# Multiplicative factorisation on one Trainium2 core: four chunks in rotation, three PSUM pairs, one update per pair of groups, a channel sum in 64x64 tiles

**Trace summary.** One profiled execution on the slowest core, in us unless ns is written; L12 is line 12 of the kernel. 1 busy time (PEld: TensorE's weight loads), 2 busy tenths in 40 slices (PEclk: granted clock), 3 DMA queues, 4 the chain that ended last, 5 costly groups with the idle time before them and its releaser, 6 DMA issues. The chain is left out here.

```text
span 6491.8 us, 228345 instructions
## 1 busy us (share of the span) xinstructions
PE 5992.2 (92%) x96819; PEld 3494.0 (54%) x96819; DVE 5290.4 (81%) x8009; ACT 3756.2 (58%) x5658; POOL 4722.1 (73%) x3268
## 2 busy tenths in 40 slices
PE   6999999999599999989999998999999999998898
PEld 3444444444355556555565555555565665565344
DVE  5676676766688888888888888888888888888677
ACT  3545555554266666656666655666665666665676
POOL 2444444444188888888888888888888888888577
PEclk9999999999799999999999999999999999999899
DMA  1111111111100000010000010000001000000322
GB/s 35 43 56 45 49 48 53 48 49 42 46 3 3 3 3 3 3 46 3 3 3 3 3 36 13 3 3 3 3 3 46 3 3 3 3 3 12 100 80 64
DMA packets 115659, 157.63 MB, mean 24 GB/s; under 512 B 30513, under 2 KB 79953, under 8 KB 114769
## 3 DMA queue, kind: packets, MB, share of 16 engines
q1 hardware_dynamic: 114768, 144.37, 7.8%
HBM read 53.67 MB, written 52.79 MB: 16 GB/s over the span
## 5 line engine op out<-in xcount | busy, mean ns | idle before, releaser
L323 ACT ACTIVATE nn_yy<-nn_P 128x612 f32<-128x612 f32 x1200 | 817.0, 681 | 1612.7 <-DVE nn_P L379 1594.6
L445 PE MATMUL nn_P<-nn_hh,fw_w 64*64 64x256 f16 x38400 | 1530.9, 273 | 216.4 <-DVE nn_nl L390 107.4
L291 POOL TENSOR_TENSOR nn_hf<-nn_hf,nn_sr 128x512 f32<-128x512 f32 (+1 forms) x800 | 1439.8, 1820 | 155.1 <-DVE nn_sr L412 155.1
L302 POOL TENSOR_TENSOR nn_hl<-nn_hf,nn_hh 128x512 f16<-128x512 f32 (+1 forms) x768 | 1266.9, 1650 | 312.4 <-ACT nn_hh L335 304.1
L445 PEld LDWEIGHTS nn_P<-nn_hh,fw_w 64*64 64x64 f16 x38400 | 1017.5, 106 | 831.1 <-issue 661.9
L452 PE MATMUL nn_P<-nn_nh,nn_w 64*64 64x512 f16 x19200 | 1316.1, 379 | 77.3 <-DVE nn_nl L390 8.8
L379 DVE SCALAR_TENSOR_TENSOR nn_P<-nn_P,nn_xs 128x612 f32<-128x612 f32 x1200 | 960.9, 801 | 229.0 <-PE nn_P L445 205.2
L385 DVE TENSOR_TENSOR nn_P<-nn_P,nn_nh 128x612 f32<-128x612 f32 x1200 | 960.6, 801 | 212.4 <-ACT nn_nh L328 206.0
L445 PE MATMUL nn_P<-nn_hl,fw_w 64*64 64x256 f16 x19200 | 992.7, 270 | 5.1 <-issue 4.7
L390 DVE SCALAR_TENSOR_TENSOR nn_nl<-nn_P,nn_nh 128x612 f16<-128x612 f32 x1200 | 952.8, 794 | 34.4
L328 ACT ACTIVATE nn_nh<-nn_yy 128x612 f16<-128x612 f32 x1200 | 856.2, 714 | 37.9
(11 more groups left out here) (225 smaller groups left out, 7757.5 us busy)
## 6 DMA issues: line engine op xcount, KB each, us to landing
xn_scratch<-at_xb SPq DMA_DIRECT2D x128, 114.8 KB
nn_xs<-xn_scratch SPq DMA_DIRECT2D x48, 306.0 KB, 3.0
at_x<-in_x SPq DMA_DIRECT2D x32, 384.0 KB, 3.8
x_scratch<-at_x SPq DMA_DIRECT2D x64, 192.0 KB, 2.1
h_scratch<-nn_hf SPq DMA_DIRECT2D x48, 256.0 KB, 2.9
ml_xt<-x_scratch SPq DMA_DIRECT2D x32, 384.0 KB, 4.2
ml_ht<-h_scratch SPq DMA_DIRECT2D x128, 96.0 KB
out<-ml_ot SPq DMA_DIRECT2D x64, 192.0 KB, 3.3
```

What stands on the lines that cost most here:

```text
L291: e.tensor_tensor(hf[c][:, g, :], hf[c][:, g, :], sr[c][:, :].unsqueeze(1).broadcast_to((128, g.stop - g.start, A_COLS)), ALU.mult).then_i ...
L302: e.tensor_tensor(hl[c][:, g, :], hf[c][:, g, :], hh[c][:, g, :], ALU.subtract).then_inc(h_lo[n], 1)
L323: e.activation(half(yy[k % RING][:, :]), Pv[k % 2], ACT.Ln).then_inc(logged, 1)
L445: return pe.matmul(out[:, 0:AC, rows_y] if near else out[:, 1:BC, rows_y], w1[rows, wp, a, 1 if near else 0, k, cols], (hh, hl)[dp][u][row ...
```

**Old kernel.**

| what | value |
|---|---|
| device time, median of 3 runs | 6489.25 us (6487.97 to 6491.06) |
| span of the profiled execution | 6491.8 us |
| TensorE matmul busy | 5992.2 us, 92% of the span |
| VectorE busy | 5290.4 us, 81% |
| GpSimd busy | 4722.1 us, 73% |
| ScalarE busy | 3756.2 us, 58% |
| first and last matmul of the channel sum (200 slots) | start at 1775.3 and 5994.0 us |
| granted TensorE clock, mean over the span | 0.988 of full speed |

**Reference program.**

```python
def nnmf_conv(x, w):                      # conv2d: 3x3, padding 1, HEADS=6 groups
    wp = jnp.abs(w)
    wp = wp / jnp.maximum(wp.sum(axis=(1, 2, 3), keepdims=True), EPS)
    wt = transpose_kernel(wp, HEADS)
    x = x / jnp.maximum(x.sum(axis=1, keepdims=True), EPS)
    h = jnp.full((x.shape[0], cout, x.shape[2], x.shape[3]), 1.0 / cout, x.dtype)
    def step(h, _):
        recon = conv2d(h, wt, HEADS)
        nu = x / jnp.maximum(recon, EPS)
        h = h * conv2d(nu, wp, HEADS)
        h = h / jnp.maximum(h.sum(axis=1, keepdims=True), EPS)
        return (h, None)
    h, _ = lax.scan(step, h, None, length=ITERS)
    return h
```

**Change tried.** Four chunks (lanes) take turns instead of two, each with its own h, x, sum and reciprocal buffers; the f16 halves of h keep two sets, and a split now also waits until the reconstruction two slots on has read the set. `P1` has three pairs of banks; `P2` falls to two banks; the channel sum has no bank of its own and uses the first bank of the middle `P1` pair. VectorE updates two groups in one instruction, and the units of normalising, splitting and the low half are three of two groups instead of 1, 1, 2, 2. The channel sum is four f32 matmuls on 64x64 tiles instead of two on 128x128. The loop over pairs of chunks is unrolled. The fixed orders of the four engines are new. The weights' second copy (index b) is merged into the first, and the MLP stage clears one PSUM bank at its start.

```diff
-        hf = [sb(f"hf{u}", [128, GROUPS, A_COLS]) for u in (0, 1)]
+        hf = [sb(f"hf{c}", [128, GROUPS, A_COLS]) for c in range(LANES)]
-        P1 = [ctx.enter_context(nc.psum_tensor(f"nn_P1{i}", [128, 2, 512], F32)) for i in range(2)]
-        P2 = ctx.enter_context(nc.psum_tensor("nn_P2", [128, 3, 512], F32))
-        PS = ctx.enter_context(nc.psum_tensor("nn_PS", [128, 512], F32))
+        P1 = [ctx.enter_context(nc.psum_tensor(f"nn_P1{i}", [128, 2, 512], F32)) for i in range(3)]
+        P2 = ctx.enter_context(nc.psum_tensor("nn_P2", [128, 2, 512], F32))
+        PS = P1[1][:, 0, :]
-        UNIT = (slice(0, 1), slice(1, 2), slice(2, 4), slice(4, 6))
+        UNIT = (slice(0, 2), slice(2, 4), slice(4, 6))
...
             def split(e, i, n):
+                if not last(i):
+                    g, u = UNIT[n], i % SETS
+                    need(e, h_norm[n], i + 1)
+                    need(e, recon, 6 * (i + SETS) + g.stop)
+                    e.activation(hh[u][:, g, :], hf[lane(i)][:, g, :], ACT.Copy).then_inc(h_hi[n], 1)
...
-            def update(e, it, g):
+            def update(e, i, p):
+                h = hf[lane(i)][:, 2 * p:2 * p + 2, :]
+                need(e, ratio, 3 * i + p + 1)
...
-                    e.tensor_tensor(hf[c][:, g, :], P2[:, g % 3, :], hf[c][:, g, :], ALU.mult).then_inc(h_raw, 1)
+                    e.tensor_tensor(h, P2[:, :, :], h, ALU.mult).then_inc(h_raw, 1)
...
             def recon_near(e, i, k):
+                u = i % SETS
+                need(e, nu_lo, 6 * i + k - 2)
...
+                if k == 1:
+                    need(e, s_back, i - 1)
...
-            def sum_up(e, it):
+            def sum_up(e, i):
                 ones = blk[:, :, :].rearrange("p x c -> p (x c)")
-                need(e, summed, count(it, 4, 4))
-                e.matmul(PS[:, :], ones, acc[chunk(it)][:, :], start=True, stop=False)
-                need(e, h_raw, count(it, 6, 6))
-                e.matmul(PS[:, :], ones, hf[chunk(it)][:, 5, :], start=False, stop=True).then_inc(total, 1)
+                need(e, summed, 4 * i + 4)
+                need(e, nu_lo, min(6 * i + 11, 6 * SLOTS))
+                e.sem_inc(go, 1)
+                for q in (LOWER, UPPER):
+                    e.matmul(PS[q, :], ones[q, q], acc[lane(i)][q, :], start=True, stop=False)
+                need(e, h_raw, 3 * i + 3)
+                e.sem_inc(go, 1)
+                for q in (LOWER, UPPER):
+                    mm = e.matmul(PS[q, :], ones[q, q], hf[lane(i)][q, 5, :], start=False, stop=True)
+                mm.then_inc(total, 1)
...
+            def step(b):
+                normalise(pool, at(b, 2), 1); add(pool, at(b, 1), 3); add(pool, at(b, 1), 4); low(pool, at(b, 3), 2); add(pool, at(b, 0), 1)
+                low(pool, at(b, 3), 1); low(pool, at(b, 2), 0); normalise(pool, at(b, 1), 0); normalise(pool, at(b, 1), 2)
+                add(pool, at(b, 0), 2)
...
+            def step(b):
+                logarithm(act, at(b, 1), 2); nu_high(act, at(b, 1), 2); split(act, at(b, 4), 2); logarithm(act, at(b, 1), 3)
+                nu_high(act, at(b, 1), 3); logarithm(act, at(b, 1), 4); nu_high(act, at(b, 1), 4); split(act, at(b, 3), 0)
+                split(act, at(b, 3), 1); logarithm(act, at(b, 1), 5); nu_high(act, at(b, 1), 5); clamp_sum(act, at(b, 2))
+                log_sum(act, at(b, 2)); exp_sum(act, at(b, 2)); logarithm(act, at(b, 0), 0); nu_high(act, at(b, 0), 0)
+                logarithm(act, at(b, 0), 1); nu_high(act, at(b, 0), 1)
...
+            def step(b):
+                nu_low(dve, at(b, 1), 4); weigh(dve, at(b, 1), 5); update(dve, at(b, 1), 0); residual(dve, at(b, 1), 5)
+                weigh(dve, at(b, 0), 0); nu_low(dve, at(b, 1), 5); sum_back(dve, at(b, 2)); refine_sum(dve, at(b, 2))
+                residual(dve, at(b, 0), 0); update(dve, at(b, 1), 1); weigh(dve, at(b, 0), 1); nu_low(dve, at(b, 0), 0)
+                weigh(dve, at(b, 0), 2); residual(dve, at(b, 0), 1); nu_low(dve, at(b, 0), 1); residual(dve, at(b, 0), 2)
+                weigh(dve, at(b, 0), 3); nu_low(dve, at(b, 0), 2); update(dve, at(b, 1), 2); weigh(dve, at(b, 0), 4)
+                residual(dve, at(b, 0), 3); nu_low(dve, at(b, 0), 3); residual(dve, at(b, 0), 4)
...
+            def step(b):
+                recon_far(pe, at(b, 1), 1, True); recon_near(pe, at(b, 1), 2); recon_far(pe, at(b, 1), 2, True)
+                corr_near(pe, at(b, 2), 2, 0); recon_near(pe, at(b, 1), 3); corr_near(pe, at(b, 2), 2, 1); recon_far(pe, at(b, 1), 3, False)
+                corr_far(pe, at(b, 2), 2, 0, False); recon_near(pe, at(b, 1), 4); corr_far(pe, at(b, 2), 2, 1, False)
+                recon_far(pe, at(b, 1), 4, False); recon_near(pe, at(b, 1), 5); corr_near(pe, at(b, 1), 0, 0); corr_near(pe, at(b, 1), 0, 1)
+                recon_far(pe, at(b, 1), 5, False); corr_far(pe, at(b, 1), 0, 0, False); recon_near(pe, at(b, 0), 0)
+                corr_far(pe, at(b, 1), 0, 1, False); sum_up(pe, at(b, 2)); recon_far(pe, at(b, 0), 0, False); corr_near(pe, at(b, 1), 1, 0)
+                corr_near(pe, at(b, 1), 1, 1); corr_far(pe, at(b, 1), 1, 0, True); corr_far(pe, at(b, 1), 1, 1, False)
+                recon_near(pe, at(b, 0), 1)
```

More of the change, by code:

```diff
@@ L131, in place_factor_weights @@
                             e.tensor_copy(
[L132 removed]
+                                fw.w1[q, part, a, :, :].rearrange("p g (x y c) -> p g x y c", x=4, y=2)[:, :, xb],
                                 src[q, :, :, s0:s0 + 2, kx].rearrange("p g c s -> p g s c")).then_inc(fw.w_placed, 1)
@@ L150, in nnmf @@
         sem = lambda n: ctx.enter_context(nc.semaphore("nn_" + n))
+        LANES = 4
+        ROUNDS = NIMG // (LANES * CHUNK)
+        ROUND = LANES * ITERS
+        SLOTS = ROUNDS * ROUND
+        SETS = 2
+        PAIRS = GROUPS // 2
         w1 = fw.w1
-        w2 = sb("w2", [128, 2, 2, 2, GROUPS, 128], F16)
+        w2 = sb("w2", [128, 2, 2, GROUPS, 128], F16)
         ident = sb("ident", [128, 128], F16)
         blk = sb("blk", [128, 8, GC])
-        hf = [sb(f"hf{u}", [128, GROUPS, A_COLS]) for u in (0, 1)]
-        hh = [sb(f"hh{u}", [128, GROUPS, A_COLS], F16) for u in (0, 1)]
-        hl = [sb(f"hl{u}", [128, GROUPS, A_COLS], F16) for u in (0, 1)]
-        xs = [sb(f"xs{u}", [128, GROUPS, 2, 2 * NB_B]) for u in (0, 1)]
+        hf = [sb(f"hf{c}", [128, GROUPS, A_COLS]) for c in range(LANES)]
+        hh = [sb(f"hh{u}", [128, GROUPS, A_COLS], F16) for u in range(SETS)]
+        hl = [sb(f"hl{u}", [128, GROUPS, A_COLS], F16) for u in range(SETS)]
+        xs = [sb(f"xs{c}", [128, GROUPS, 2, 2 * NB_B]) for c in range(LANES)]
         nh_flat = sb("nh", [128, GROUPS * B_COLS], F16)
@@ L195, in PT @@
             return bank.bitcast(F16)[:, 0:512]
+        TURNS = 4 * GROUPS // 4
         hi16 = np.float16(H_SCALE / CH)
         hi, lo = (float(np.array([v, v], np.float16).view(np.float32)[0]) for v in (hi16, H_SCALE / CH - float(hi16)))
[L200 to L207, removed]
@@ L209, in back @@
-        def back(t, k, b, lag):
-            k, i = k + (b - lag) // SLOTS, (b - lag) % SLOTS
-            return (t, k, i) if t is not None or 0 <= k < PAIRS else None
-        def only(f):
[L214 to L221, removed]
+        lane = lambda i: i % LANES
@@ L223, in need, with at @@
+        first = lambda i: i % ROUND < LANES
+        last = lambda i: i % ROUND >= ROUND - LANES
+        final = lambda i: i >= SLOTS - LANES
+        def at(b, lag):
+            return b - lag if 0 <= b - lag < SLOTS else None
+        def only(f):
+            return lambda e, i, *a: f(e, i, *a) if i is not None else None
         def need(e, sem, n):
-            if not (isinstance(n, int) and n <= 0):
+            if n > 0:
                 e.wait_ge(sem, n)
-        chunk = lambda it: it[2] % 2
@@ L238, in pair @@
[L238 to L248, removed]
@@ L250, in _ @@
-            for u in (0, 1):
-                for g in range(GROUPS):
[L252 to L257, removed]
+                    if r:
+                        e.wait_ge(weighed, 6 * (ROUND * r - LANES + c) + g + 1)
+                    j = 2 * (LANES * r + c)
+                    e.dma_start(xs[c][:, g, :, :], x_dram[j:j + 2, g].rearrange("i p n -> p i n")).then_inc(x_loaded[c], 16)
@@ new lines, in store_h @@
+            def store_h(e, c, r):
+                for n in range(len(UNIT)):
+                    e.wait_ge(h_norm[n], ROUND * (r + 1) - LANES + c + 1)
+                j = 2 * (LANES * r + c)
+                for g in range(GROUPS):
+                    e.dma_start(h_dram[j:j + 2, g].rearrange("i p n -> p i n"), hf[c][:, g, :].rearrange("p (i n) -> p i n", i=2)).then_inc(h_stored[c], 16)
+            for c in range(LANES):
+                load_x(sp, c, 0)
+            for r in range(ROUNDS):
+                more = r + 1 < ROUNDS
+                for c in range(LANES + 1):
+                    if more and c < LANES:
+                        load_x(sp, c, r + 1)
```

(144 more changed lines are left out.)

96 lines of the change are left out of this document (34 added, 62 removed).

**Estimate beforehand.** No engine was saturated; waiting between fixed orders filled the rest. A slot of 19.4 us instead of 21.14, over a floor of 18.4, takes 1.74 us off 200 slots, 350 us off 6489: 6140 us, range 6020 to 6330.

**Effect.** Faster: a run takes 6.8% less time than it did.

The kernel after takes 6046.05 us (median of 4 runs, 6044.01 to 6051.74) beside 6490.16 us of the kernel before: ratio 0.9316, 95% interval 0.9304 to 0.9327. That is 444 us less. The profiled execution's span is 6049.8 us. The first and last matmuls of the channel sum's first part start at 1775.0 and 5549.1 us, 199 slots apart, so a slot lasts 3774.1 / 199 = 18.97 us; before it was (5992.5 - 1775.3) / 199 = 21.19 us. The 2.23 us between them, 200 times, are 445 us: the whole gain lies in the factorisation.

The account below looks back on a forecast made before the run.

Parts of the forecast that it names:

- Drains: 0.3 us each, three fewer, 0.9 us a slot: TensorE, factorisation: six settled far halves behind a drain become three, at 0.3 us each, taking 0.9 us off a slot.
- The sum: no wait behind it, about 0.5 us a slot: TensorE, channel sum: held 2.5 us; with 64x64 tiles still near 2 us, but without the 0.52 us wait for VectorE.
- The floor: 18.4 us a slot for VectorE and GpSimd, 18.3 for TensorE: Factorisation slot: least time each engine needs after the change, so a slot can't be shorter than 18.4 us.
- the 0.2 to 0.4 us forecast: VectorE and GpSimd, each slot: merged instructions save only their starts, some 0.2 to 0.4 us.
- Three engines this evenly loaded in fixed orders won't all close up; I take 19.4 us: Factorisation slot: expected 19.4 us rather than the 18.4 us floor, 1.74 us off each of 200 slots, 350 us.
- The feared way to a slower end: Channel sum: ring in the middle bank pair plus f32 tiles run serially, 2 us more; 6580 us; slower 0.10.
- The ring: Middle bank pair: two reconstructions, their VectorE and ScalarE passes, the sum and its inversion wait on each other in a circle.

Follow-up runs that it names:

- without the hold: Kernel after with the 128x128 channel sum and the inversion's first step written back to PSUM, so the second reads one operand from SBUF: 6111.78 us.
- two runs that undid a part: Kernel after with the channel sum as 128x128 matmuls again: 6412.04 us; kernel after with a drain before all nine far halves: 6613.17 us.
- the slower kernel: Kernel after with the channel sum as two 128x128 f32 matmuls again, all else kept: 6412.04 us, ratio 0.9871.

**Why the prediction was right.**

The forecast was 6140 us (6020 to 6330), by a slot of 19.4 us instead of 21.14; measured were 6046 us and 18.97 us. Direction and mechanism were right, and the gain was larger than the likeliest case by 94 us.

**The main cause.** A slot (one iteration of one chunk, 200 in all) takes TensorE less time. Without the waits that the profile lists, TensorE needed about 20.53 us a slot before and 18.69 us after, and those waits fell from 0.66 to 0.28 us: 2.23 us a slot, or 445 us of the measured 444. By the matmuls' start times most of it is two things. The new order puts other groups' matmuls between the two halves of a reconstruction or correlation, where TensorE stood still in a drain before: three drains fewer, 0.29 us each, are 0.87 us. And the time that TensorE gives to the channel sum fell from 2.78 to about 1.8 us (an estimate from one slot), another 1.0 us; of the 2.78 us, 0.52 were a wait for VectorE and 0.28 one for GpSimd's last addition. That drains set the time was tried: with one put before the second half of all nine reconstructions and correlations of a slot instead of three, and an unrelated hold of VectorE by GpSimd kept out of the comparison, the kernel took 6360 us beside 6083 us. The new order needs the third pair of banks: with two pairs the kernel took 7926 us, TensorE waiting 538 us of 2000 for VectorE's low half of nu.

**Drains: 0.3 us each, three fewer, 0.9 us a slot.** The mechanism was right, and so was the price, 0.29 us each by start times. Six more drains, 1.7 us a slot, lengthened the slot by 1.38 us only, 0.23 us each, since a part fell into waits that TensorE had anyway.

**The sum: no wait behind it, about 0.5 us a slot.** Right in kind. The wait for VectorE's low half behind the sum, 49.6 us in 94 slots before (0.53 us each), has gone, and matmuls of the next far half start inside the sum; the wait ahead of the sum, for GpSimd, was not seen. But the credit isn't the 64x64 form's: put alone into the kernel before it gave 6496 us beside 6492 us, and put back to 128x128 in the new order, without the hold, it cost 28 us and no wait for VectorE's low half was listed. What removed the wait is the new order with its third pair of banks, which has a reconstruction ready behind the sum.

**The floor: 18.4 us a slot for VectorE and GpSimd, 18.3 for TensorE.** The busy times came to 18.16, 18.67 and 18.27 us. For TensorE that is in part luck: the forecast took the 0.52 us wait and three whole drains off a busy time of 19.65 us that holds no wait and only a part of a drain. What TensorE needs, its drains included, is the 18.69 us. VectorE gained 0.44 us by the merged update (three of 1216 ns for six of 681), a little more than the 0.2 to 0.4 us forecast. GpSimd's merged instructions saved 0.36 us, but its three low halves took 2289 ns each instead of 2139 beside VectorE, 0.45 us in all, which took that back. It didn't matter: with nearly a fifth of GpSimd's busy time left out, 241 instead of 295 us of 300, the kernel took 6055 us.

**The step that was off: "Three engines this evenly loaded in fixed orders won't all close up; I take 19.4 us".** That allowance of 1.0 us over the floor was mis-sized; 0.57 us was needed. GpSimd didn't hold the slot, and the orders fit the other two to within 0.28 us a slot of listed waits on TensorE and, from 3000 to 5000 us, about 55 us in 105 slots on VectorE.

**The feared way to a slower end** was that the sum's f32 tiles run one after the other and that the sum, sitting in the middle bank pair, makes a ring. The two tiles of a step started within 0.11 us of each other, and the steps 0.43 us apart. The ring is there but had some 0.4 us to spare: with the inversion's first step (the sum is inverted in two steps on VectorE) written back into that bank, so that the bank is held for the 0.7 us of the second step too, the next reconstruction in it started 0.10 us after that step in all of 105 slots, and the kernel took 6083 us, 37 us more. What wasn't seen at all is that GpSimd can block that second step; in the kernel after it costs little only because the step begins 0.05 us ahead of GpSimd's instruction (in the slot read).

**What stays open.** What four chunks add by themselves was not run, nor the third pair under the old orders; the new orders reach further back in time than two chunks allow. Some 0.4 of the 2.23 us a slot are in neither the drains nor the sum and were not isolated. VectorE, busy for 287 of 300 us, was never given less to do, so its share in holding the slot isn't known. Nor is it known what the remaining 0.28 us a slot on TensorE waits for; the profile names no releaser.

**What to carry to other kernels.**

A drain between two dependent halves of an accumulation is TensorE's time though the list of TensorE's waits doesn't have it, nor the short waits (0.28 us ahead of the sum here): read them from the start times, and look for independent matmuls to put between, which need a free bank. A busy share of 98% doesn't name the limit; take work off that engine and see whether the time moves. And when undoing a part costs more than its price, look for another instruction that has grown: here each of two runs that undid a part lost 250 to 300 us to a VectorE instruction that GpSimd held up.

**What the runs showed of the hardware that was not expected.**

A VectorE instruction of 128x512 with both inputs in SBUF took 2491 ns in the mean when GpSimd's 2.1 us instruction on SBUF had begun just before it, and 691 ns with one input moved to PSUM; when VectorE came first, GpSimd's pair took 4.73 us instead of 4.23. Whether GpSimd's instruction began 0.21 us before VectorE's or 0.05 us behind it decided between the two, and with the hold taken away the slower kernel went from 6412 to 6112 us.

Two f32 matmuls on separate 64x64 tiles start 0.04 to 0.11 us apart, and f16 matmuls of other tiles start while they run: within 1.72 us of sum, eleven of the next far half's matmuls had started or were starting (1, 2, 2 and 6 in the four steps). The f32 steps themselves are hardly shorter than those of 128x128 matmuls: 0.43 us beside 0.43 to 0.53.

The move between 64x64 and 128x128 matmuls took about 0.1 us each way where nothing else was waited for, in the new order with the 128x128 sum and the hold taken away:

```profile
3004.41 0.63 PE L434 MATMUL nn_P<-nn_nl,nn_w 64*64 64x512 f16 x8
3004.96 1.12 PE L507 MATMUL nn_P<-nn_acc,nn_blk 128*128 128x512 f32 x2
```

The eight matmuls issue in 0.43 us, so 0.12 of the 0.55 us are the move; GpSimd's additions had ended over 1 us earlier. The Trainium skill, in "TensorEngine Tiling (Array Packing)", section "Key Properties", says that changing the tiling mode drains TensorE; the gap is shorter than the 0.29 us of a drain elsewhere in these traces, and no run isolated it.
